# Sparse attention: sample indices read into 35 Pool registers during the norm, all columns copied by Pool

**Trace summary.** One profiled execution on the slowest core, in us unless ns is written; L12 is line 12 of the kernel. 1 busy time (PEld: TensorE's weight loads), 2 busy tenths in 40 slices (PEclk: granted clock), 3 DMA queues, 4 the chain that ended last, 5 costly groups with the idle time before them and its releaser, 6 DMA issues.

```text
span 2725.1 us, 49102 instructions
## 1 busy us (share of the span) xinstructions
PE 2131.3 (78%) x15147; PEld 1418.5 (52%) x15147; DVE 1664.0 (61%) x2415; ACT 1597.4 (59%) x2580; POOL 700.3 (26%) x980
## 2 busy tenths in 40 slices
PE   6978889978889968888978888628665788843876
PEld 4544447544447534446644446416653577622665
DVE  4568857578857668857668857505322777642432
ACT  6458888458888458888548878404432154622442
POOL 0123320123320123320023311360560300063153
PEclk8969999979999979999969999758877899966876
DMA  3044300043310033310033310422012000223013
GB/s 112 10 120 123 123 22 10 10 118 119 119 32 10 3 113 119 119 38 15 0 104 120 118 50 14 93 63 64 36 41 64 10 22 1 55 59 107 12 39 120
DMA packets 116959, 172.13 MB, mean 63 GB/s; under 512 B 13728, under 2 KB 75168, under 8 KB 116512
## 3 DMA queue, kind: packets, MB, share of 16 engines
q1 hardware_dynamic: 107552, 150.66, 19.3%
q0 software_dynamic: 9216, 19.02, 1.9%
HBM read 85.19 MB, written 82.35 MB: 61 GB/s over the span
## 4 chain that ended last, share of the span: by engine, by line
PE 58%; DVE 18%; issue 8%; another core or an unknown queue 7%; ACT 4%; DMA 2%; POOL 1%; DVEq 1%; SPq 0%; ACTq 0%; POOLq 0%
DVE hmx L1899 11%; PE ps L867 9%; PE ps L833 9%; PE ps L767 2%; PE ps L731 2%; PE ps L737 2%; PE ps L682 2%; PE ps L688 1%; PE ps L1263 1%; PE ps L1240 1%; PE ps L1155 1%; PE ps L1188 1%; PE ps L718 1%; PE ps L719 1%
## 5 line engine op out<-in xcount | busy, mean ns | idle before, releaser
L1474 ACT ACTIVATE hpt<-ps 128x1024 f32<-128x1024 f32 x512 | 519.1, 1022 | 44.8 <-PE ps L854 41.6
L833 PE MATMUL ps<-hqk 24*128 24x256 f32 x2048 | 274.1, 353 | 153.9 <-DVE hmx L1899 112.6
L1899 DVE TENSOR_REDUCE hmx<-ps 128x4 f32<-128x1024 f32 x280 | 339.2, 1225 | 65.5 <-PE ps L833 58.9
L833 PEld LDWEIGHTS ps<-hqk 24*128 24x128 f32 x2048 | 165.7, 202 | 367.8 <-DVE hmx L1899 226.6
L867 PE MATMUL ps<-hpt,hvx 128*32 128x256 f32 x4096 | 286.1, 399 | 0.0
L854 PE MATMUL ps<-hqk 26*128 26x256 f32 x2048 | 267.0, 341 | 1.6 <-ACT hpt L1474 1.6
L2438 POOL DMA_INDIRECT back_scratch<-ys,xslot x160 | 153.6, 960 | 270.6 <-ACT ys L1596 230.4
L1498 ACT ACTIVATE hrow<-ps 128x512 f32<-128x512 f32 x232 | 138.6, 597 | 123.3 <-PE ps L833 123.3
L1892 DVE TENSOR_REDUCE hmx<-ps 128x2 f32<-128x512 f32 x232 | 160.8, 693 | 70.2 <-PE ps L833 70.2
L854 PEld LDWEIGHTS ps<-hqk 26*128 26x128 f32 x2048 | 159.1, 192 | 20.2 <-issue 12.6
L1908 DVE TENSOR_REDUCE hmx<-hrow 128x2 f32<-128x512 f32 x232 | 159.7, 688 | 11.5
(11 more groups left out here) (326 smaller groups left out, 5384.0 us busy)
## 6 DMA issues: line engine op xcount, KB each, us to landing
hqk_scratch<-hqks SPq DMA_DIRECT2D x64, 768.0 KB, 3.2
hqk<-hqk_scratch SPq DMA_DIRECT2D x256, 192.0 KB
slot_scratch<-filler SPq DMA_DIRECT2D x10, 1040.0 KB, 15.7
xslot<-slot_scratch SPq DMA_DIRECT2D x20, 520.0 KB
yback<-back_scratch SPq DMA_DIRECT2D x32, 256.0 KB, 4.4
mw<-mw_in SPq DMA_DIRECT2D x10, 516.5 KB, 3.6
w12raw<-w_in SPq DMA_DIRECT2D x1, 2560.0 KB, 9.2
back_scratch<-ys,xslot POOLq DMA_INDIRECT x160
```

Source lines behind the costliest of these rows:

```text
L833: return mm(ps[:, bank + o % 2, qt * SEQ:(qt + 1) * SEQ], hqk[r][32 * g:32 * g + 24, j, 0, qt * P:(qt + 1) * P], hqk[r][32 * g:32 * g + 24 ...
L1474: A(hpt[:, j, g:g + 2, :, :], ps[:, 2 + g:4 + g, :], ACT.Exp, scale=QSCALE).then_inc(hd_exp, 1)
L1899: V.tensor_reduce(hmx[:, r].rearrange("p t (g j) -> p g t j", j=4)[:, g:g + 2, :, j], ps[:, bank:bank + 2, :].rearrange("p x (t k) -> p x ...
```

**Starting point.**

| what | value |
|---|---|
| time, median of 3 runs | 2738.97 us (2736.66 to 2752.05) |
| the profiled execution's own time | 2727.18 us |
| its span | 2725.1 us |
| granted TensorE clock, mean of the span | 0.891 of full speed |
| PE / DVE / ACT / POOL busy | 2131.3 / 1664.0 / 1597.4 / 700.3 us |
| chain that ended last, by engine | PE 58%, DVE 18%, issue 8% |

**Computes.**

```python
# x is 16 sequences x 256 tokens x 128 features; 16 heads of 8 features
SAMPLE_K = TOP_U = 35
x = x + sparse_attention(layernorm(x))           # this step:
q, k, v = heads(x @ Wq.T + bq), heads(x @ Wk.T + bk), heads(x @ Wv.T + bv)
k_sample = k[:, :, sample_idx, :]                # 35 positions, the same for all sequences
scores_sample = einsum('bhqd,bhsd->bhqs', q, k_sample) * scale
m = scores_sample.max(-1) - scores_sample.mean(-1)
_, top_idx = top_k(m, TOP_U)                     # 35 queries of each head
out_top = softmax(q[top_idx] @ k.T * scale) @ v  # the other queries get mean(v)
```

**Change tried.** The load of the indices is issued at the beginning of the program, ahead of the expert weights, and their conversion runs on VectorE after the first norm; the two tiles that must live from then on have a place of their own. Between the gates EXP_F1 and LN_B Pool reads all 35 indices into registers, one after the other, ahead of the small constants that it makes there. After LN_B Pool copies all 35 columns, without a loop; VectorE copies none.

```diff
--- before.py
+++ after.py
@@ -27,7 +27,6 @@
 EXPERTS, SHARED = 16, 4
 BLOCKS = EXPERTS + SHARED
 SAMPLES = TOP = 35
-POOL_FIVES = 4
 SC = SAMPLES + 1
 EPS = 1e-5
 QSCALE = 1.0 / DH ** 0.5
@@ -102,6 +101,8 @@
         halfsum = at("halfsum", [P, 2, P])
         acol = at("acol", [P, 5])
         spread = at("spread", [P, P])
+        idx_i = at("idx_i", [P, SAMPLES], I32)
+        idx_c = at("idx_c", [P, SAMPLES], I32)
         work = top[0]
         end = nc.sbuf_usable_end
 
@@ -270,10 +271,8 @@
         assert w[0] <= end, (w[0], end)
 
         w = [work + (3 * 16 + 3 * 4 + 3 * 4) * 1024]
-        idx_i = at("idx_i", [P, SAMPLES], I32, where=w)
         idx_f = at("idx_f", [P, SAMPLES], where=w)
         idx_n = at("idx_n", [P, SAMPLES], where=w)
-        idx_c = at("idx_c", [P, SAMPLES], I32, where=w)
         xg = at("xg", [P, BATCH, SC], where=w)
         ksg = at("ksg", [P, BATCH, SC], where=w)
         headmask = at("headmask", [P, HEADS], where=w)
@@ -319,7 +318,6 @@
         w3_set = sem("w3_set")
         idx_ready = sem("idx_ready")
         column_taken = sem("column_taken")
-        column_copied = sem("column_copied")
         gathered = sem("gathered")
         sampled = sem("sampled")
         mask_ready = sem("mask_ready")
@@ -568,6 +566,7 @@
             def load_attention(l):
                 sp.dma_start(tw[:], tw_d[ds(l, 1)].rearrange("o p n -> (o p) n")).then_inc(load_t, 16)
 
+            sp.dma_start(idx_i[:], idx_d).then_inc(load_i, 16)
             sp.dma_start(w12raw[:], w12_d).then_inc(load_g, 16)
             sp.wait_ge(setup_done, 1)
             load_layer(0)
@@ -648,7 +647,6 @@
             passed(sp, STAGE_A)
             experts(0)
             passed(sp, LN_B)
-            sp.dma_start(idx_i[:], idx_d).then_inc(load_i, 16)
             sp.wait_ge(mask_ready, 1)
             sp.dma_start(rank_d.rearrange("(g r) n -> r g n", g=2), mwork[:]).then_inc(mask_stored, 16)
             sp.wait_ge(mask_stored, 16)
@@ -2105,28 +2103,24 @@
                     V.tensor_tensor(res[:, c * CH:(c + 1) * CH], ps[:, c, :], res[:, c * CH:(c + 1) * CH], ALU.add)\
                         .then_inc(e_out, 1)
 
-            def choose():
-
+            def indices():
                 dve.wait_ge(load_i, 16)
                 link(V.tensor_copy(idx_f[:], idx_i[:]))
                 link(V.tensor_scalar(idx_n[:], idx_f[:], 0.0, float(SEQ), ALU.is_lt, ALU.mult))
                 link(V.tensor_tensor(idx_f[:], idx_f[:], idx_n[:], ALU.add))
                 link(V.tensor_scalar(idx_n[:], idx_f[:], 0.0, float(SEQ - 1), ALU.max, ALU.min))
                 V.tensor_copy(idx_c[:], idx_n[:]).then_inc(idx_ready, 1)
-                dve.wait_ge(idx_ready, 1)
+
+            def choose():
+
                 xn = xa[:].rearrange("p (b s) -> p b s", s=SEQ)
-                with dve.Fori(POOL_FIVES, SAMPLES // 5) as g:
-                    at_ = [dve.value_load(idx_c[0:1, ds(g * 5 + k, 1)], min_val=0, max_val=SEQ - 1) for k in range(5)]
-                    for k in range(5):
-                        V.tensor_copy(xg[:, :, ds(g * 5 + k, 1)], xn[:, :, ds(at_[k], 1)]).then_inc(column_copied, 1)
                 V.tensor_reduce(xsum[:].unsqueeze(2), xn, AX.X, ALU.add).then_inc(sb_mean, 1)
                 dve.wait_ge(sb_mean, 1)
                 V.tensor_scalar(xmean[:], xsum[:], 1.0 / SEQ, None, ALU.mult).then_inc(sb_mean, 1)
                 dve.wait_ge(pool_step, cleared(LAYERS - 1) + 2)
                 link(V.tensor_reduce(row16[:], step16[:], AX.X, ALU.add))
                 link(V.tensor_tensor(rowrank[:], first7[:], row16[:].broadcast_to([ROWS, TILES]), ALU.add))
-                dve.wait_ge(column_copied, SAMPLES - 5 * POOL_FIVES)
-                dve.wait_ge(column_taken, 5 * POOL_FIVES)
+                dve.wait_ge(column_taken, SAMPLES)
                 link(V.tensor_reduce(mxq[:, 0, 0, :].rearrange("p (b o) -> p b o", o=1), xg[:, :, 0:SAMPLES], AX.X,
                                      ALU.add))
                 V.tensor_scalar(xg[:, :, SAMPLES], mxq[:, 0, 0, :], 1.0 / SAMPLES, None, ALU.mult)\
@@ -2273,6 +2267,7 @@
             gate(dve, SETUP)
             norm(0, xa)
             gate(dve, LN0)
+            indices()
             for n, (h_, l_) in enumerate(((w1h, w1l), (w2h, w2l))):
                 dve.wait_ge(act_step, n + 1)
                 V.tensor_tensor(l_.rearrange("p k n -> p (k n)"), w12raw[:, n, :],
@@ -2489,6 +2484,8 @@
             gate(pool, STAGE_A)
             experts(0)
             gate(pool, EXP_F1)
+            pool.wait_ge(idx_ready, 1)
+            samples = [pool.value_load(idx_c[0:1, k:k + 1], min_val=0, max_val=SEQ - 1) for k in range(SAMPLES)]
             for r in range(3):
                 G_.memset(svx[:, r, :, D:D + 1], 1.0)
             G_.iota(steps35[:], pattern=[[1, TOP]], base=1, channel_multiplier=0, allow_small_or_imprecise_dtypes=True)
@@ -2510,12 +2507,9 @@
             pool.wait_ge(pool_step, cleared(LAYERS - 1) + 5)
             G_.tensor_copy(headrep[:], headmask[:].unsqueeze(1).broadcast_to([P, ROWS // HEADS, HEADS])).then_inc(pool_step, 1)
 
-            pool.wait_ge(idx_ready, 1)
             xn = xa[:].rearrange("p (b s) -> p b s", s=SEQ)
-            with pool.Fori(0, POOL_FIVES) as g:
-                at_ = [pool.value_load(idx_c[0:1, ds(g * 5 + k, 1)], min_val=0, max_val=SEQ - 1) for k in range(5)]
-                for k in range(5):
-                    G_.tensor_copy(xg[:, :, ds(g * 5 + k, 1)], xn[:, :, ds(at_[k], 1)]).then_inc(column_taken, 1)
+            for k in range(SAMPLES):
+                G_.tensor_copy(xg[:, :, k:k + 1], xn[:, :, ds(samples[k], 1)]).then_inc(column_taken, 1)
 
             pool.wait_ge(sampled, 2)
             with pool.Fori(0, BATCH // 2) as i:
```

**After the run.** Change in run time: -0.49%.

The changed kernel takes 2728.88 us (median of 20 runs, 2717.05 to 2737.14), the kernel before 2739.18 us (median of 20 runs beside them). The ratio, which is that of the means of the 20 runs, is 0.9951 with a 95% interval of 0.9935 to 0.9967. Taken of 2739.18 us that is a gain of 13.4 us, with an interval of 9.0 to 17.8 us; the two medians lie 10.3 us apart, inside it.

The account below looks back on a forecast made before the run. Register loading was taken to bound the 22.6 us behind the second norm's gate; 14.9 us saved there, less 1.8 us of loads outlasting Pool's idle time, gave 13 us net and 2726 us, range 2720 to 2737.

Parts of the forecast that it names:

- What bounded the stretch: From the second norm's closing gate to the first column matmul: register loading, 3.2 of 4.0 us per five-column Pool group.
- What the stretch would be: From the second norm's closing gate to the first matmul on gathered columns: 7.7 us instead of 22.6, 14.9 us saved.
- What the move costs: Pool's 35 register loads during the second norm: 0.56 us each, 19.6 us, 1.8 us more than Pool's idle time.
- The start, put at nothing: At the program's start: one small load and five short VectorE operations, put at no cost.
- The strongest way to the slower side: At the second norm's gate: loads stretch it by nearly 22.4 us, time about 2746 us; chance of slower 0.04.

**Why the prediction was right.**

The kernel became 13.4 us faster (0.49%, interval 9.0 to 17.8 us), where the prediction had 13 us (0.48%) and 2726 us; the runs gave 2728.88 us beside 2739.18 for before. That the gains agree within half a microsecond is in part luck, as the interval is 9 us wide and the medians alone give 10.3 us; the firmer agreement is in the two stages that the change touches, where 13.28 us were gained and 14.9 less 1.8 were forecast. **The main cause: 35 register loads, which stood behind the gate that ends the norm, in loops on two engines (0.63 us each on Pool, 0.71 on VectorE) with every other engine idle, now run on Pool, at 0.56 us each, while the other three compute the norm.** With everything of the change in place but these loads put back behind the gate, norm and gather took 45.09 us against 40.85 before and 27.57 with the change, and the kernel was slower than before by 0.3% (ratio 1.003, 1.0012 to 1.0049).

Point by point:

- **What bounded the stretch.** The prediction said register loading, not copying: five copies in 0.81 us, the loads for them in 3.2 us. It held: in the chain of waits through this stretch, which runs over VectorE, the loads are 38.7% and the copies 4.9%. The loads did not become cheap by standing outside a loop: as 35 in a row they take 0.56 us each, and behind the gate, on Pool alone, they cost more than the loops on two engines did.
- **What the stretch would be** from the gate to the first matmul on the columns. Said: 7.7 us instead of 22.6, with 5.6 for the copies. Measured: 7.35, with 5.21 for the copies, 0.149 us each. Of the 15.25 us saved, 2.70 are the index load and conversion, as the kernel before showed with that part alone; the other 12.55 come from the loads out of the stretch together with the copies on one engine.
- **What the move costs.** Said: 0.56 us a load, estimated between bounds of 0.44 and 0.64 by taking off the loop's address arithmetic, without a sum, 19.6 us in all, 1.8 us longer than Pool's idle time, so that Pool holds the gate. Measured: 19.6 us, and a norm 1.97 us longer. With 30 loads instead of 35 the norm was back at 18.24 us and nothing else changed: the cost is the last loads that stick out, not some disturbance of the norm. The mechanism held; that 0.56 was met so closely rests on that estimate, as the bounds would have given 0 and 4.6 us.
- **The start, put at nothing.** The prediction gave the early index load and conversion no cost. This step was missed, by a little: the first weight split behind the second gate began at 36.37 to 36.66 us in three profiles of the changed kernel and at 35.92 and 36.24 in two of before, 0.5 us later in the mean. Three other runs with the same start began it at 36.17, 36.71 and 36.74, so the size is uncertain.
- **The strongest way to the slower side.** It named loads that don't run under the norm, at 2746 us. The kernel with the loads put back behind the gate comes to the same, and took 2747.39 us beside 2741.08; that it lies near 2746 is in part chance, as the loads cost it 19.6 us and not 22.4, and the kernel before was 2 us slower beside it. In the changed kernel the condition didn't come true: Pool has only small constants to make besides, and the 35 loads take 19.6 us there, as long as behind the gate.

On the price of a load, the Trainium skill's page "Runtime: NRT & Kernel Launch", section Instruction fetch mechanics, has about 200 ns for each register that is loaded from HBM, even in bulk. Taken over to these loads, which read SBUF, the figure would make an estimated 7 us of 35 loads, well hidden. The trace has 283 ns for the load and 147 ns for the bounds arithmetic behind it, 0.56 us from one to the next, so the measurement decides: 19.6 us, which is more than the norm could hide. The same section says that a taken branch whose target lies outside the window already fetched stalls the engine until the target is there, and names this as one reason why kernels prefer full unrolling. As a mechanism of this kernel that would make the loops the cost. The trace of the kernel before doesn't bear it out as the main cause: a pass of Pool's loop took 4.00 us, of which five loads at 0.56 us and five copies in 0.81 us make 3.6, so that about 0.4 us is left for the loop and its moving addresses.

**What to carry to other kernels.**

Reading an index into a register holds up the queue of its engine (0.56 us each here on Pool, nearly four times a copy of 0.15 us), so a row of such loads belongs where that engine is idle and its input already there, not right ahead of the operations that use them. Count the idle time that they are to fill: at a gate that all engines pass, every load that runs past that idle time becomes time of the whole kernel (35 loads held the gate 1.97 us, 30 not at all). A gain of half a per cent is read from the stretch that the change touches, which repeated within 0.1 us, while whole executions of one kernel lay 20 us apart.

**What the runs showed of the hardware that was not expected.**

The executions of the changed kernel lay between 2717.05 and 2737.14 us, and their times go with the mean granted clock: the fastest had 0.892, the slowest 0.884. Part of this comes in steps. The sparse attention behind the columns, with the same instructions and the same busy time of VectorE (181.9 to 182.1 us where it was read), took 244 or 249 us. One place where the two sorts part lies 85 to 91 us behind the first matmul on the columns. The window of 6.4 us there in the first profile of the changed kernel, which took 248.5 us for the stage:

```profile
2189.60:2196.00 6.40, 5.18 (x28) 5.04 (x29) 5.45 (x10) 2.26 (x5) 0.00 (x0) 0.73 0.25 79
```

The same window, counted from the same matmul, in its first repeat, which took 244.4 us:

```profile
2187.52:2193.92 6.40, 5.95 (x42) 5.59 (x43) 5.59 (x9) 3.19 (x7) 0.00 (x0) 1.00 0.24 69
```

The granted clock is 0.73 against 1.00, that is, half of 2.4 GHz for about half of the window, and TensorE gets 28 matmuls through instead of 42. The other three profiles of the slower sort have 0.74 to 0.77 in this window, the other three of the quicker sort 1.00. A second place is the end of the stage, between VectorE's last two reciprocals: 8.6 us at a granted clock of 0.80 in the slower sort, 7.0 us at 1.00 in the quicker. At the first place the clock didn't fall after idleness: in the 11.6 us ahead TensorE was busy for 10.57 us in the slower case and for 9.57 us in the profile of the kernel before, which stayed at 1.00. Why it falls in one execution and not in the next was not found.
